# Cross-attention and quantised FFN on eight cores: the residual of all four tiles added on chip, every tile stored once, and new orders on all engines

### Which function is being tuned?

```python
def _layernorm(x):  return (x - mean(x)) / sqrt(var(x) + 1e-5)

a = einsum('bqd,bkd->bqk', _layernorm(x), ctx)
x = x + einsum('bqk,bkd->bqd', softmax(a), ctx)          # y in the kernel

def _dynamic_quant(v, inv_smooth):
    v = v * inv_smooth
    scale = maximum(max(abs(v), axis=-1) / 127, 1e-8)
    return clip(round(v / scale), -127, 127), scale

h = bfloat16(_layernorm(x))
qg, sg = _dynamic_quant(h, inv_gate);  qu, su = _dynamic_quant(h, inv_up)
inter = silu(qg @ w_gate.T * sg * s_wgate) * (qu @ w_up.T * su * s_wup)
qi, si = _dynamic_quant(bfloat16(clip(inter, -10, 10)), inv_inter)
x = x + qi @ w_down.T * si * s_wdown                     # H = 1024, I = 512
```

### Which lines change?

Tiles 0 to 2 no longer store `ys` early and no longer add by DMA: `ADDED_BY_DMA` is empty, so each of them gets two `res_added` steps (halves, 128x512), five of the six on POOL and one on DVE, and one store of the whole tile issued by SyncE. All tables are new. Loads: `x:1`, `x:2` and `x:3` come ahead of most of the context, `inv_gate` comes later, and `w_up` comes ahead of `w_gate`. ACT gets all eight roundings of gate and up and no longer does the checks between them: five of the six checks stand behind the roundings, three of these behind its last other step; the sixth, on DVE, is behind the last residual. POOL gets six of the eight smoothings of gate and up (three before) and three of the four normalisations (two before); DVE has two and one, and takes three of the eight `q_kept` copies of gate and up from ACT.

```diff
 LOADS = """
-x0_half:0 x0_half:1 ctx_t:0 ctx:0 x:1 ctx_t:1 ctx:1 inv_gate:0 inv_up:0 x:2 ctx_t:2 ctx:2 x:3 ctx_t:3 ctx:3
-w_gate:0 w_gate:1 w_up:0 w_up:1 s_gate:0 s_up:0 inv_inter:0 s_down:0 w_down:0 w_down:1
+x0_half:0 x0_half:1 ctx_t:0 x:1 x:2 ctx:0 ctx_t:1 x:3 inv_up:0 ctx:1 ctx_t:2 inv_gate:0 ctx:2 ctx_t:3 ctx:3
+w_up:0 w_up:1 w_gate:0 w_gate:1 s_up:0 s_gate:0 s_down:0 inv_inter:0 w_down:0 w_down:1
 """
 LAST_HALVES = (0, 1)
-ADDED_BY_DMA = (0, 1, 2)
+ADDED_BY_DMA = ()
 DVE_ORDER = """
...
-rounded_inter:1 gate_made:3 up_made:3 most_inter:2 down_scaled0:0 scale_inter:2 inter_clipped:3 inverse_inter:2
-down_scaled1:0 down_scaled0:1 most_inter:3 judged:0 scale_inter:3 inverse_inter:3 down_scaled1:1 down_scaled0:2
-down_scaled1:2 down_scaled0:3 res_added0:3 down_scaled1:3 res_added1:3
+inter_clipped:3 down_scaled0:0 down_scaled1:0 most_inter:3 down_scaled0:1 scale_inter:3 inverse_inter:3
+down_scaled1:1 down_scaled0:2 res_added1:1 down_scaled1:2 down_scaled0:3 res_added0:3 down_scaled1:3
+res_added1:3 checked:4 checks_summed:0 judged:0
 """
 ACT_ORDER = """
-x_centred:1 exp_made:0 probs_t_kept:0 x_t_kept1:1 exp_made:1 probs_t_kept:1 y_squared:0 x_t_kept1:2 x_t_kept0:2
-y_squared:1 x_centred:3 exp_made:2 x_t_kept1:3 probs_t_kept:2 checked:0 rounded_up:0 q_kept_gate:0 y_squared:2
-exp_made:3 silu_loaded:0 checked:2 probs_t_kept:3 q_kept_up:0 q_kept_gate:1 checked:3 y_squared:3 q_kept_up:1
-silu_made:0 q_kept_up:2 q_kept_gate:2 silu_made:1 checked:4 rounded_gate:3 checked:5 q_kept_gate:3 q_kept_up:3
-silu_made:2 silu_made:3 q_kept_inter:1 rounded_inter:2 q_kept_inter:2 rounded_inter:3 q_kept_inter:3
+x_t_kept0:0 x_t_kept1:0 exp_made:0 probs_t_kept:0 x_t_kept1:1 x_centred:2 y_squared:0 exp_made:1 x_t_kept0:2
+probs_t_kept:1 x_t_kept1:2 x_centred:3 exp_made:2 x_t_kept1:3 probs_t_kept:2 y_squared:1 rounded_gate:0
+rounded_up:0 y_squared:2 exp_made:3 probs_t_kept:3 q_kept_up:0 rounded_up:1 q_kept_up:1 y_squared:3
+rounded_gate:1 silu_loaded:0 rounded_gate:2 rounded_up:2 q_kept_gate:2 silu_made:0 q_kept_up:2 silu_made:1
+rounded_gate:3 rounded_up:3 silu_made:2 q_kept_inter:0 q_kept_up:3 checked:0 silu_made:3 q_kept_inter:1
+checked:1 q_kept_inter:2 rounded_inter:3 q_kept_inter:3 checked:2 checked:3 checked:5
 """
 POOL_ORDER = """
-x_rstd:0 x_rstd:1 exp_bias:1 y_mean:0 x_rstd:2 y_var:0 y_rstd:0 y_normed:0 y_var:1 y_rstd:1 x_rstd:3 exp_bias:2
-y_normed:1 rounded_gate:0 smoothed_gate:1 smoothed_up:1 scale_gate:1 exp_bias:3 y_rstd:2 rounded_gate:1
-scale_up:1 smoothed_gate:2 rounded_up:1 y_mean:3 rounded_up:2 y_var:3 y_rstd:3 rounded_gate:2 inter_made:0
-inter_clipped:0 scale_gate:3 smoothed_inter:0 scale_up:3 rounded_up:3 rounded_inter:0 inter_clipped:1
-inter_made:2 inter_clipped:2 smoothed_inter:2 inter_made:3 smoothed_inter:3 accumulated:0 accumulated:1
-accumulated:2
+x_rstd:0 exp_bias:0 x_rstd:1 y_mean:0 y_rstd:0 x_rstd:2 smoothed_gate:0 x_rstd:3 y_mean:1 scale_up:0
+scale_gate:0 y_var:1 y_rstd:1 y_normed:1 y_mean:2 smoothed_gate:1 y_rstd:2 y_normed:2 scale_gate:1
+smoothed_gate:2 smoothed_up:2 y_var:3 y_rstd:3 y_normed:3 smoothed_up:3 smoothed_gate:3 inter_made:0
+inter_clipped:0 inter_made:1 inter_clipped:1 rounded_inter:0 smoothed_inter:1 inter_clipped:2 scale_inter:1
+smoothed_inter:2 rounded_inter:1 rounded_inter:2 smoothed_inter:3 res_added0:0 res_added1:0 res_added0:1
+res_added0:2 res_added1:2
 """
 PE_ORDER = """
...
-projected_up:3 lowered0:0 q_turned_inter:1 lowered1:0 lowered0:1 flag_summed:0 q_turned_inter:2 lowered1:1
-lowered0:2 q_turned_inter:3 lowered1:2 lowered0:3 lowered1:3
+projected_up:3 q_turned_inter:1 lowered0:0 lowered1:0 q_turned_inter:2 lowered0:1 lowered1:1 lowered0:2
+q_turned_inter:3 lowered1:2 lowered0:3 lowered1:3 flag_summed:0
 """
```

More of the change, by code:

```diff
@@ L33 @@
 LOADS = """
-x0_half:0 x0_half:1 ctx_t:0 ctx:0 x:1 ctx_t:1 ctx:1 inv_gate:0 inv_up:0 x:2 ctx_t:2 ctx:2 x:3 ctx_t:3 ctx:3
-w_gate:0 w_gate:1 w_up:0 w_up:1 s_gate:0 s_up:0 inv_inter:0 s_down:0 w_down:0 w_down:1
+x0_half:0 x0_half:1 ctx_t:0 x:1 x:2 ctx:0 ctx_t:1 x:3 inv_up:0 ctx:1 ctx_t:2 inv_gate:0 ctx:2 ctx_t:3 ctx:3
+w_up:0 w_up:1 w_gate:0 w_gate:1 s_up:0 s_gate:0 s_down:0 inv_inter:0 w_down:0 w_down:1
 """
 LAST_HALVES = (0, 1)
-ADDED_BY_DMA = (0, 1, 2)
+ADDED_BY_DMA = ()
 DVE_ORDER = """
-x_stats0:0 x_stats1:0 x_mean:0 x_centred:0 x_t_kept1:0 x_t_kept0:0 x_stats0:1 x_stats1:1 x_mean:1 row_max:0
@@ L41 @@
[L41 to L45, removed]
@@ L46 @@
-up_made:0 scale_gate:2 inverse_gate:2 y_normed:3 smoothed_gate:3 gate_made:1 most_gate:3 smoothed_up:3
-inverse_gate:3 most_up:3 most_inter:0 inverse_up:3 scale_inter:0 up_made:1 inverse_inter:0 inter_made:1
-gate_made:2 up_made:2 smoothed_inter:1 q_kept_inter:0 most_inter:1 checks_summed:0 scale_inter:1 inverse_inter:1
-rounded_inter:1 gate_made:3 up_made:3 most_inter:2 down_scaled0:0 scale_inter:2 inter_clipped:3 inverse_inter:2
-down_scaled1:0 down_scaled0:1 most_inter:3 judged:0 scale_inter:3 inverse_inter:3 down_scaled1:1 down_scaled0:2
@@ L51 @@
-down_scaled1:2 down_scaled0:3 res_added0:3 down_scaled1:3 res_added1:3
+x_stats0:0 x_stats1:0 x_mean:0 x_centred:0 x_stats1:1 x_stats0:1 x_mean:1 row_max:0 x_centred:1 x_stats1:2
+x_stats0:2 x_t_kept0:1 x_mean:2 exp_inv:0 y_made0:0 y_made1:0 x_stats1:3 row_max:1 exp_bias:1 y_var:0 x_stats0:3
+exp_inv:1 y_normed:0 smoothed_up:0 x_mean:3 y_made0:1 most_up:0 row_max:2 exp_bias:2 y_made1:1 most_gate:0
+exp_inv:2 x_t_kept0:3 inverse_up:0 inverse_gate:0 y_made0:2 y_made1:2 smoothed_up:1 row_max:3 exp_bias:3
@@ new lines @@
+most_up:1 exp_inv:3 y_var:2 scale_up:1 inverse_up:1 most_gate:1 q_kept_gate:0 y_made0:3 inverse_gate:1 y_made1:3
+y_mean:3 most_gate:2 scale_gate:2 most_up:2 inverse_gate:2 scale_up:2 q_kept_gate:1 up_made:0 inverse_up:2
+gate_made:0 most_up:3 scale_up:3 up_made:1 gate_made:1 most_gate:3 inverse_up:3 smoothed_inter:0 scale_gate:3
+inverse_gate:3 most_inter:0 scale_inter:0 inverse_inter:0 gate_made:2 up_made:2 q_kept_gate:3 inter_made:2
+most_inter:1 inverse_inter:1 gate_made:3 most_inter:2 scale_inter:2 inverse_inter:2 up_made:3 inter_made:3
@@ L67 @@
+scale_gate:0 y_var:1 y_rstd:1 y_normed:1 y_mean:2 smoothed_gate:1 y_rstd:2 y_normed:2 scale_gate:1
[3 more added lines that the diff above has]
+res_added0:2 res_added1:2
 """
 PE_ORDER = """
-x_turned1:0 x_turned0:0 scored:0 x_turned0:1 probs_turned:0 x_turned1:1 attended0:0 scored:1 attended1:0
@@ L75 @@
-lowered0:2 q_turned_inter:3 lowered1:2 lowered0:3 lowered1:3
+x_turned0:0 x_turned1:0 scored:0 x_turned1:1 probs_turned:0 x_turned0:1 attended0:0 attended1:0 scored:1
+x_turned1:2 x_turned0:2 probs_turned:1 attended0:1 scored:2 attended1:1 x_turned1:3 probs_turned:2 x_turned0:3
+attended0:2 attended1:2 scored:3 q_turned_up:0 q_turned_gate:0 probs_turned:3 attended0:3 attended1:3
+q_turned_up:1 projected_up:0 projected_up:1 q_turned_gate:1 projected_gate:0 q_turned_gate:2 projected_gate:1
+q_turned_up:2 projected_gate:2 projected_up:2 q_turned_gate:3 q_turned_inter:0 q_turned_up:3 projected_gate:3
```

### What does the profiler show before the change?

One profiled execution on the slowest core, in us unless ns is written; L12 is line 12 of the kernel. 1 busy time (PEld: TensorE's weight loads), 2 busy tenths in 40 slices (PEclk: granted clock), 3 DMA queues, 4 the chain that ended last, 5 costly groups with the idle time before them and its releaser, 6 DMA issues.

```text
span 86.3 us, 1059 instructions; the slowest of 8 cores (82.5 to 86.3 us)
## 1 busy us (share of the span) xinstructions
PE 58.8 (68%) x318; PEld 34.9 (40%) x318; DVE 56.3 (65%) x117; ACT 40.3 (47%) x59; POOL 44.4 (51%) x58
## 2 busy tenths in 40 slices
PE   5974806996938025999944999599679999960000
PEld 5963805591428022449432345444344423410000
DVE  1096183216931996559997389999999999685000
ACT  6000027203180555956899949599991355300000
POOL 3015012000574189995899637999678787430000
PEclk9999999569999995559996599999999999999555
DMA  0969998999799999989999999310000000999993
GB/s 3 290 180 296 332 340 279 319 304 292 245 325 361 357 342 334 338 219 228 329 249 338 363 395 380 150 80 11 4 0 0 0 0 0 55 213 213 140 266 105
DMA packets 4760, 18.71 MB, mean 217 GB/s; under 512 B 528, under 2 KB 528, under 8 KB 3984
## 3 DMA queue, kind: packets, MB, share of 16 engines
q1 hardware_dynamic: 4320, 17.04, 61.0%
q0 software_dynamic: 432, 1.57, 11.8%
HBM read 14.94 MB, written 3.67 MB: 216 GB/s over the span
## 4 chain that ended last, share of the span: by engine, by line
DMA 23%; PE 15%; DVE 15%; POOL 13%; ACT 9%; issue 8%; SPq 7%; DVEq 0%; POOLq 0%
DMA xs<-x 23%; PE wide_ps L753 8%; PE wide_ps L810 4%; POOL inter_b L300 4%; DVE most L598 4%; ACT yb L494 3%; DVE inter L629 2%; ACT junk_act L527 2%; SPq L371 2%; POOL contexts L292 2%; DVE xs L638 2%; SPq L375 2%; DVE gate L620 2%; SPq L369 2%; ACT L512 1%
## 5 line engine op out<-in xcount | busy, mean ns | idle before, releaser
L753 PE MATMUL wide_ps<-contexts,probs_t 128*128 128x512 f32 x16 | 11.9, 874 | 2.8 <-ACT probs_t L488 2.7
L740 PE MATMUL score_ps<-contexts,xnt 128*128 128x128 f32 x64 | 9.1, 303 | 2.3 <-ACT xnt L475 1.3
L559 DVE BATCH_NORM_STATS2 x_st<-xs 128x6 f32<-128x512 f32 x8 | 5.2, 687 | 8.4 <-DMA xs<-x 8.4
L740 PEld LDWEIGHTS score_ps<-contexts,xnt 128*128 128x128 f32 x64 | 8.8, 218 | 3.7 <-issue 3.7
L728 PE MATMUL turn_ps<-ident,ys 128*128 128x128 f32 x32 | 4.7, 288 | 7.7 <-ACT ys L469 6.7
L590 DVE SCALAR_TENSOR_TENSOR ys<-wide_ps,exp_inv,xs 128x512 f32<-128x512 f32 x8 | 5.9, 747 | 5.9 <-PE wide_ps L753 5.9
L598 DVE TENSOR_REDUCE most<-contexts 128x1 f32<-128x1024 f32 x8 | 9.7, 1209 | 0.0
L527 ACT ACTIVATE junk_act<-w_f 128x2048 bf16<-128x2048 uint16 x5 | 9.5, 1901 | 0.0
L810 PE MATMUL wide_ps<-w_f,qi_t 128*128 128x512 bf16 x32 | 8.2, 388 | 0.1
L795 PE MATMUL gate_ps<-w_f,q_gate_t 128*128 128x512 bf16 x32 | 7.9, 387 | 0.0
L292 POOL TENSOR_SCALAR contexts<-contexts,q_inv 128x1024 f32<-128x1024 f32 x6 | 7.2, 1197 | 0.9 <-DVE q_inv L605 0.7
(11 more groups left out here) (81 smaller groups left out, 110.7 us busy)
## 6 DMA issues: line engine op xcount, KB each, us to landing
contexts<-ctx_t SPq DMA_DIRECT2D x4, 512.0 KB, 12.3
contexts<-ctx SPq DMA_DIRECT2D x4, 512.0 KB, 15.8
w_f<-w_gate SPq DMA_DIRECT2D x2, 1024.0 KB, 25.5
w_f<-w_up SPq DMA_DIRECT2D x2, 1024.0 KB, 28.8
w_f<-w_down SPq DMA_DIRECT2D x2, 1024.0 KB, 27.0
xs<-x SPq DMA_DIRECT2D x3, 512.0 KB, 14.5
out<-ys SPq DMA_DIRECT2D x3, 512.0 KB, 21.4
out<-xs POOLq DMA_DIRECT2D x3, 512.0 KB, 7.5
```

The lines of the kernel that those rows point to most:

```text
L740: last = pe.matmul(scores, xnt[:, t, c, :], cts[:, t, c, :], start=(c == 0), stop=(c == DC - 1))
L753: pe.matmul(wide_ps[h][:], probs_t[:, t, :], cs[:, t, half(h)], start=True, stop=True).then_inc(signal(f"attended{h}", n), 1)
```

### How fast was the old version?

| what | us |
|---|---|
| time, median of 3 runs (slowest core) | 89.09 |
| lowest and highest of the 3 | 88.52, 89.8 |
| span of the profiled execution, slowest core (the page has no other time of it) | 86.3 |
| spans of the eight cores in it | 82.5 to 86.3 |
| busy: PE / DVE / POOL / ACT | 58.8 / 56.3 / 44.4 / 40.3 |
| read from DRAM / written | 14.94 MB / 3.67 MB |

### What did the forecast say?

The prediction took the wait for x's last block until 27.75 us and the 7.5 us tail of tile 3's stores to bound the kernel. It summed 89.1 - 2.0 (tail) - 2.5 (front) = 84.6 us, range 81.0 to 88.5.

### What happened to the run time?

Run time went down by 5.9%.

The change took 83.4 us (median; 82.69 to 85.82) against 89.1 us for the kernel before. The ratio is 0.941, with a 95% interval of 0.929 to 0.953: faster by 5.9%.

What follows compares the result with a forecast made beforehand.

Steps and rivals of the forecast that it cites:

- the mechanism in front: Before tile 3's attention: x lands earlier, so that attention leaves the middle of the FFN stretch and TensorE's FFN products start earlier.
- Both terms of the sum: 2.0 us off at the tail and 2.5 us off in front, taken from 89.1 us to give 84.6 us.
- The front: forecast 2.5 us: Start to FFN stretch: earlier x and moved checks, against three more POOL smoothings, start TensorE's FFN products earlier, worth 2.5 us.
- ScalarE's checks that leave the middle: FFN stretch: five checks, 9.5 us of ScalarE, leave the path there; counted within the 2.5 us in front.
- The tail: forecast 2.0 us: Behind the last residual: 3.5 us from faster landing of the last stores, less 1.5 us lost to POOL's additions.
- The first step: Tail: without accumulating transfers, tile 3's last halves land in something like 3.7 us, not 7.2, giving back 3.5 us.
- the 1.5 us for POOL's additions holding tile 2's store: Tail: five additions, about 1.6 us each, start behind 71.6 us, end near 79.6; tile 2's store follows, losing 1.5 us.
- the flag: Tail: ScalarE's three last checks end near 81 us and the flag near 83 us, beside the stores; no separate term.
- POOL as the pacer: FFN stretch: 7.5 us more smoothing makes POOL pace it, and late additions hold the last store: 91 us; slower, chance 0.14.
- the transfers are the whole cause: Theory set up for the experiments: the gain is the accumulating transfers and early stores that are gone; no chance given.

### Why was the prediction near, and which of its terms missed?

The forecast was 84.6 us, within 81.0 to 88.5, 4.5 us less than the kernel before; measured were 83.4 us against 89.1, 5.7 us less. The direction and the mechanism in front were right. Both terms of the sum were mis-sized, in opposite directions: of the span, 4.45 us came off in front (forecast 2.5) and 0.45 at the end (forecast 2.0). That their sum, 4.9 us, is so near to the 4.5 forecast is luck.

**The main cause.** Two edits make the measured gain, and they add. Moving the blocks x:1 to x:3 ahead in the loads, with nothing else changed, took 0.970 of the time before (0.961 to 0.979). Adding the residual on chip for all tiles, with nothing else changed, took 0.968 (0.958 to 0.977). Both together on the old tables of the engines took 0.940 by two runs, too few for an interval; the whole change took 0.941 (0.929 to 0.953). So the rest of the new orders added nothing net that these runs can tell.

**The front: forecast 2.5 us, found 4.45.** The prediction said that the late x keeps tile 3's attention inside the FFN stretch, and that only an earlier start of TensorE's FFN products counts. That is what happened, but larger: tile 3's attention ended at 42.3 us of the span in place of 49.9, and the last residual at 74.34 in place of 78.79. What was missed is that a block of x that comes late costs more than its own tile. VectorE works strictly in its order; it stood 3.2 us for tile 3's x, and tile 2's row maximum, whose scores were ready at 27.8 us, ran at 31.5; with x moved alone it ran at 28.2. The late x thus held two tiles. Moving x alone brought the last residual 3.9 us forward. The prediction also counted ScalarE's checks that leave the middle; they are not needed for this gain, since with x moved alone a load of an activation table and a check still stood in tile 3's way. Nor did all five leave the FFN stretch: in the change two of them ran at 59.8 and 63.3 us. What they are worth by themselves was not tried.

**The tail: forecast 2.0 us, found 0.45.** The first step, that the last halves of tile 3 land in about 3.7 us once the accumulating transfers are gone, held: they landed in 3.1 us in place of 7.2. The Trainium skill's page "DMA: Bandwidth & Descriptors", section "Issuing engines are not separate DMA queues", says that DMAs started by ScalarE, SyncE or GpSimd run on the same 16 DMA engines and interleave. The traces agree: beside GpSimd's transfers SyncE's stores took 7.2 us, and putting the transfers back into the changed kernel made it 7.0 again. The step that failed is the 1.5 us for POOL's additions holding tile 2's store. They began at 65.7 us, not 71.6, took 1.37 us each, not 1.6, and were over at 72.4 us, ahead of the last residual. What filled the tail instead is the flag. The prediction put it at 83 us "beside the stores" and gave it no term, though its own sum had the span end at 81.8 us (86.3 less 4.5), before that flag. The change moves the last checks of the weights behind the last residual, the flag stands at 76.28 us, and the program ended 5.1 us later, with every engine idle and the last store landed 4.3 us before the end. With the same residual edit in the old tables, where the flag is early, the end came 3.9 us behind the last residual; in the change 7.05. So in the changed kernel the residual on chip is worth less: with the adding by DMA put back, the changed kernel took 0.956 of the time before (no interval), against 0.941. With the checks earlier in the changed kernel the time fell to 0.920 of the kernel before (0.913 to 0.926).

**How the new tables come out at zero.** Against the two edits on the old tables, the change has its last residual 2.1 us earlier (74.34 against 76.47) and its end 2.9 us later behind it (7.05 against 4.1): by one trace of each a loss of 0.8 us of span, by the times nothing that can be measured. Part of what they win in front is a cost of the residual on chip: on the old tables it put the last residual back by 1.2 us (80.02 against 78.79), and by 1.6 us where x was moved as well (76.47 against 74.90); in the changed kernel it cost nothing there (74.34 against 74.27 with the adding by DMA put back). With the flag out of the way the new tables are worth something: 0.920 with the checks earlier, against the 0.940 of the two edits alone.

**The rivals.** The forecast's case for slower, POOL as the pacer through 7.5 us more smoothing, did not come: its six smoothings took 6.4 us more than the three before, but roundings left it, and it was busy for 45.3 us, only 0.9 more. That the transfers are the whole cause falls too: with the adding by DMA put back, the changed kernel still took 84.78 us beside 88.72.

**A coupling.** The new loads belong to the new tables. All of them on the old tables took 1.053 (1.040 to 1.065): the gate's weights then come behind those of up, and TensorE stood 6.9 us for them. The old loads under the new tables took 88.99 us beside 88.72: the whole gain gone.

What fills the 5.1 us behind the flag stays open. All five engines read the flag at once at 76.3 us, in 0.46 to 0.55 us each, so some 4.5 us lie behind the reads. The Trainium skill's page "Runtime: NRT & Kernel Launch", section "Instruction fetch mechanics", says that a taken branch out of the window of prefetched instructions waits for a DMA fetch. The trace fits: in this stretch two instruction transfers, 0.02 and 0.01 MB, began at about 78.2 us. But no row shows which engine waited for them, or how long.

### What carries over to other kernels?

Where engines work in a fixed order, an input that steps of several tiles queue behind can be worth loading ahead of others that are needed sooner: here moving three blocks of x, 1.5 MB, ahead of context blocks of the same size was worth 3%. When a wait at the end is taken away, look at what ends next; a check that was moved to the end, to run beside the stores, can become the end itself. An order of loads and an order of work are one decision; half of it cost 5% here.

### What did the runs show of the hardware?

An accumulating transfer kept the DMA engines busy about twice as long for each byte as a plain one. The queues of the kernel before (packets, MB, share of 16 engines' span of 86.3 us):

```profile
q1 hardware_dynamic: 4320, 17.04, 61.0%
q0 software_dynamic: 432, 1.57, 11.8%
```

The plain queue took 0.610 x 86.3 / 17.04 = 3.1 us for a MB, the accumulating one 0.118 x 86.3 / 1.57 = 6.5 us. The three other traces with accumulating transfers give 1.9 to 2.0 times by the same sum.

VectorE's addition of a half of the residual (128x512) took 0.69 us behind GpSimd's last addition, and 1.05 to 1.6 us beside GpSimd's additions (1.05 and 1.58 us in the change, 1.61 and 1.56 us with the two edits on the old tables).

From the making of the flag to the end of the program went 5.1 us in the change and 5.6 us with the checks earlier, with no engine at work. Where the flag had been made 8 us before the last residual (the two edits on the old tables), the program ended 4.1 us behind that residual. There the last half landed at 80.2 us, 0.4 us before the end, so the last engine's read of the flag, begun at 76.9 us, and its branch can have outlasted that landing by 0.4 us at most.
